# Eight sublayers on one core: quantised attention's preparation moved between engines and begun in the fourth sublayer's last slots

### What does this kernel compute?

```python
# C:  q = ln(q, qln_w, qln_b);  p = softmax(q @ k.T / sqrt(128))
# D:  scores = q @ k.T / sqrt(16), causal;  probs = softmax(scores)
#     h = rmsnorm(x);  gate = silu(h @ W_in.T + mod * (h @ A) @ B);  up = h @ W_up.T
#     x + (gate * up) @ W_down.T
# E, from x (normalised) and cond (the context):
q = (x @ Wq + bq).reshape(1, B * N, H, hd)
kv = (cond @ Wkv + bkv).reshape(1, -1, 2, H, hd)
k, v = (kv[:, :, 0], kv[:, :, 1])
q = _fq_sym(q * scale, axis=-1)   # s = max|x|/127; round(x/s)*s
k = _fq_sym(k, axis=-1)           # a scale for each key and head
v = _fq_sym(v, axis=2)            # a scale for each feature over ALL keys
attn = _fq_unsigned(softmax(q @ k.T), axis=-1)
out = (attn @ v) @ Wp + bp
```

### What was edited?

Three things change. In C and D the maxima are written as negatives by the reduction itself, and the multiplication behind it is gone; the softmax scale goes into q instead (in C into the per-head weight and bias of q, once; in D into the copy of q that ScalarE makes anyway). E's first two context batches are projected, and their k rounded, inside D: TensorE projects batch 0 behind the last step's last up projection and batch 1 at the start of the last slot, and VectorE rounds them ahead of the last addition to x. In E's preparation the two differences of each batch, the memsets and the scaled bias go from VectorE to GpSimd, TensorE no longer waits for x ahead of the context batches, and the queries' work keeps its place behind the first batch that is left.

```diff
@@ C_prepare
+            q_head = c_head.rearrange("p (a b) -> p a b", a=2)[:, :, 0:2]
+            ch.link(nc.vector.tensor_scalar(q_head, q_head, DC ** -0.5, None, ALU.mult))
@@ largest (C); maximum (D) is changed in the same way
-                ch.link(nc.vector.tensor_reduce(mx, heads4(SBANK), AX.X, ALU.max))
-                nc.vector.tensor_scalar(mx, mx, -DC ** -0.5, None, ALU.mult).then_inc(C_max.sem, 1)
+                nc.vector.tensor_reduce(mx, heads4(SBANK), AX.X, ALU.max, negate=True).then_inc(C_max.sem, 1)
@@ exps (C); exps (D) in the same way
-                    last = nc.scalar.activation(C_[g]["p"][:, h, :], PS[:, SBANK, h * P:(h + 1) * P], ACT.Exp, scale=DC ** -0.5,
+                    last = nc.scalar.activation(C_[g]["p"][:, h, :], PS[:, SBANK, h * P:(h + 1) * P], ACT.Exp,
@@ D_scalar slot
-                    nc.scalar.copy(D_qk[:, 0].rearrange("p t x -> p (t x)"), PS[:, 0:2, :].rearrange("p a b -> p (a b)")).then_inc(D_qcopied.sem, 1)
+                    nc.scalar.activation(D_qk[:, 0].rearrange("p t x -> p (t x)"), PS[:, 0:2, :].rearrange("p a b -> p (a b)"), ACT.Copy,
+                                         scale=DD ** -0.5).then_inc(D_qcopied.sem, 1)
@@ D_vector slot, behind product(f2, 3) and ahead of add(f2)
+                if f2 == STEPS - 1 and layers > 4:
+                    E_early_vector(dve, ch)
@@ D_tensor slot: at its start, ahead of down(f2, 2); and behind up(f, 3)
+                if f2 == STEPS - 1 and layers > 4:
+                    E_early_tensor(pe, 1)
...
+                if f == STEPS - 1 and layers > 4:
+                    E_early_tensor(pe, 0)
@@ E_project_kv and E_rounded_k are project_kv and rounded_k, moved out; new:
+        EARLY = G
+        def E_early_tensor(pe, b):
+            if b == 0:
+                pe.wait_ge(weights_in[4], weights_sent[4])
+            else:
+                pe.wait_ge(D_silus.sem, D_silus.at(STEPS - 1, CHUNKS - 1))
+            E_project_kv(pe, b)
+        def E_early_vector(dve, ch):
+            dve.wait_ge(weights_in[4], weights_sent[4])
+            for b in range(EARLY):
+                E_rounded_k(dve, ch, b)
@@ E_before_tensor
-            pe.wait_ge(x_done.sem, 4 * NB)
-            for b in range(NB + LAG):
+            for b in range(EARLY, NB + LAG):
                 if b < NB:
-                    project_kv(b)
+                    E_project_kv(pe, b)
                 if b >= LAG:
                     turn_kstack(b - LAG)
-                if b == 1:
+                if b == EARLY + 1:
+                    pe.wait_ge(x_done.sem, 4 * NB)
                     for g in range(G):
                         E_turn_x(pe, 0, g)
-                if b == 2:
+                if b == EARLY + 2:
                     for g in range(G):
                         E_project_q(pe, 0, g)
-                if b in (4, 5):
-                    E_turn_stack(pe, 0, b - 4)
+                if b == EARLY + 4:
+                    pe.wait_ge(E_cleared.sem, E_cleared.nth(0, 0))
+                if b in (EARLY + 4, EARLY + 5):
+                    E_turn_stack(pe, 0, b - EARLY - 4)
@@ E_before_vector: the memsets, the scaled bias, less_high and less_middle are gone, and
             norm_stats(ch, 0)
-            for b in range(NB + G):
-                if b < NB:
-                    rounded_k(b)
+            for b in range(EARLY, NB):
+                E_rounded_k(dve, ch, b)
                 if b == NB - 1:
                     nc.vector.tensor_reduce(E_vs[:, 1, :], E_v.rearrange("p b d -> p d b"), AX.X, ALU.max,
                                             apply_absolute_value=True).then_inc(E_vmax.sem, 1)
-                if b >= G:
-                    less_middle(b - G)
-                if 0 <= b - 1 < NB:
-                    less_high(b - 1)
-                if b == 0:
+                if b == EARLY:
                     E_normed_x(dve, 0)
...
@@ E_before_gpsimd (less_high and less_middle as they were, with nc.gpsimd)
-            norm_gpsimd(pool, ch, 0)
-            E_add_bias(pool, 0)
+            pool.wait_ge(D_up.sem, D_up.at(STEPS - 1, CHUNKS - 1))
+            for g in range(G):
+                ch.link(nc.gpsimd.memset(E_[g]["kstack"][:, :, 3, :], 0.0))
+                ch.link(nc.gpsimd.memset(E_[g]["stack"][:, :, 3, :], 0.0))
+                ch.link(nc.gpsimd.memset(E_[g]["qT"][ROWS:, :, :], 0.0))
+            ch.link(nc.gpsimd.memset(ones_b, 1.0))
+            for b in range(NB + 1):
+                if b < NB:
+                    less_high(b)
+                if b:
+                    less_middle(b - 1)
+                if b == 1:
+                    pool.wait_ge(D_down.sem, D_down.at(STEPS - 1))
+                    ch.wait(ch.n)
+                    ch.link(nc.gpsimd.memset(E_[0]["qT_odd"][0:ROWS, :, :], 0.0))
+                    ch.link(nc.gpsimd.memset(E_[1]["qT_odd"][0:ROWS, :, :], 0.0))
+                    pool.sem_inc(E_cleared.sem, 1)
+                    norm_gpsimd(pool, ch, 0)
             pool.wait_ge(E_vmax.sem, E_vmax.nth(0, 0))
             nc.gpsimd.partition_all_reduce(E_vs[:, 0, :], E_vs[:, 1, :], P, bass.bass_isa.ReduceOp.max).then_inc(E_vall, 1)
+            pool.wait_ge(weights_in[4], weights_sent[4])
+            ch.link(nc.gpsimd.tensor_scalar(E_bias[:, 3 * D:4 * D], E_bias[:, 3 * D:4 * D], gates[:, 0, 2:3], None, ALU.mult))
+            E_add_bias(pool, 0)
```

More of the change, by code:

```diff
@@ L1780, in exps @@
                     last = nc.scalar.activation(D_p[:, j, tt, :], PS[:, j, tt * P:(tt + 1) * P], ACT.Exp,
-                                                scale=DD ** -0.5, bias=small[:, g, m:m + 1], accum_out=small[:, g, 16 + m:17 + m])
+                                                bias=small[:, g, m:m + 1], accum_out=small[:, g, 16 + m:17 + m])
                 last.then_inc(D_exp.sem, 1)
@@ L2112, in program @@
         E_biased = follow(B_hq)
+        E_cleared = follow(B_hqT)
         E_vs_col = root[:, 0, 40:42]
@@ L2138, in program, with E_project_kv @@
         LAG = G + 1
-        def E_before_tensor(pe, ch):
-            def project_kv(b):
-                g = b % G
-                ctx_loaded(pe, b // G, g)
-                if b >= G:
[L2146 to L2149, removed]
+        EARLY = G
+        def E_project_kv(pe, b):
+            g = b % G
+            ctx_loaded(pe, b // G, g)
+            if b >= G:
+                pe.wait_ge(E_kvread.sem, E_kvread.nth(0, b - G))
+            for k in range(KC):
+                last = nc.tensor.matmul(bank(g, 0), ctxT[:, g, k, :], wE["kv"][:, k, :], start=k == 0, stop=k == KC - 1)
+            last.then_inc(E_kv.sem, 1)
+        def E_early_tensor(pe, b):
[4 more added lines that the diff above has]
+            E_project_kv(pe, b)
+        def E_before_tensor(pe, ch):
             def turn_kstack(b):
@@ L2213, in step_of @@
             ch.link(nc.vector.tensor_scalar(s, s, 1.0 / 127, least, ALU.mult, ALU.max))
-        def E_before_vector(dve, ch):
[L2217 to L2253, removed]
@@ new lines, in E_rounded_k @@
+        def E_rounded_k(dve, ch, b):
+            g = b % G
+            e = E_[g]
+            dve.wait_ge(E_kv.sem, E_kv.nth(0, b))
+            if b >= G:
+                dve.wait_ge(E_ku.sem, E_ku.nth(0, b - G))
+            nc.vector.tensor_tensor(E_v[:, b, :], bank(g, 0)[:, D:2 * D], E_bias[:, 2 * D:3 * D], ALU.add).then_inc(ctx_read[g], 1)
+            read = nc.vector.tensor_tensor(e["kt"], bank(g, 0)[:, 0:D], E_bias[:, D:2 * D], ALU.add)
+            read.then_inc(E_kvread.sem, 1)
+            dve.wait_ge(E_kvread.sem, E_kvread.nth(0, b))
+            s, r = root[:, g, 0:16], root[:, g, 16:32]
+            step_of(ch, e["kt"], s, 1e-8)
+            ch.link(nc.vector.reciprocal(r, s))
+            ch.link(nc.vector.tensor_tensor(heads16(e["kt"]), heads16(e["kt"]), over_d(r), ALU.mult))
+            ch.link(nc.vector.tensor_scalar(e["kt"], e["kt"], MAGIC, MAGIC, ALU.add, ALU.subtract))
+            nc.vector.tensor_tensor(heads16(e["kt"]), heads16(e["kt"]), over_d(s), ALU.mult).then_inc(E_kt.sem, 1)
@@ L2260, in E_before_vector @@
                                             apply_absolute_value=True).then_inc(E_vmax.sem, 1)
-                if b >= G:
-                    less_middle(b - G)
-                if 0 <= b - 1 < NB:
-                    less_high(b - 1)
-                if b == 0:
+                if b == EARLY:
                     E_normed_x(dve, 0)
-                if b == 2:
+                if b == EARLY + 2:
                     for g in range(G):
                         E_read_q(dve, 0, g)
-                if b in (3, 4):
-                    E_quantised_q(dve, ch, 0, b - 3)
-                    E_switch(ch, 0, b - 3)
+                if b in (EARLY + 3, EARLY + 4):
+                    E_quantised_q(dve, ch, 0, b - EARLY - 3)
+                    E_switch(ch, 0, b - EARLY - 3)
         def E_values(dve, ch):
@@ L2288, in E_before_gpsimd, with less_high, less_middle @@
         def E_before_gpsimd(pool, ch):
```

(17 more changed lines are left out.)

9 lines of the change are left out of this document (4 added, 5 removed).

### What did one profiled run look like?

The page is one execution under the profiler, slowest core; times in us unless marked ns, Lnnn a source line. Parts: engine busy times, 40 slices in busy tenths (PEclk is TensorE's granted clock), DMA queues, the critical chain, the costliest instruction groups (busy, mean ns, idle before and its releaser), DMA issues.

```text
span 1590.3 us, 26885 instructions
## 1 busy us (share of the span) xinstructions
PE 1272.9 (80%) x9108; PEld 917.8 (58%) x9108; DVE 1171.8 (74%) x2664; ACT 993.8 (62%) x2905; POOL 286.8 (18%) x369
## 2 busy tenths in 40 slices
PE   5775665589798898898799998567777777998898
PEld 4663443256566675676567776334444444886686
DVE  4776889788989989887543542889898898784353
ACT  2665776588787787885454660368888888332221
POOL 0001232244353343353000000000101000001000
PEclk7996786699999999999889999769898978996999
DMA  5300100100000000000700000000000000100000
GB/s 216 154 4 27 80 0 0 57 1 8 1 1 7 0 1 7 0 2 1 279 1 1 1 1 1 20 1 2 1 0 0 0 1 1 53 0 1 0 1 27
DMA packets 13585, 38.14 MB, mean 24 GB/s; under 512 B 2201, under 2 KB 8866, under 8 KB 10802
## 3 DMA queue, kind: packets, MB, share of 16 engines
q1 hardware_dynamic: 13490, 36.99, 6.2%
HBM read 35.94 MB, written 1.05 MB: 23 GB/s over the span
## 4 chain that ended last, share of the span: by engine, by line
DVE 41%; PE 40%; issue 8%; ACT 8%; POOL 1%; DVEq 0%; another core or an unknown queue 0%; DMA 0%; SPq 0%; ACTq 0%; POOLq 0%
DVE small L2534 8%; DVE work L2544 4%; PE PS L3111 3%; DVE work L1214 2%; PE PS L1944 2%; PE PS L1428 2%; PE PS L1975 2%; PE PS L1869 2%; DVE work L1226 2%; DVE work L1264 2%; DVE small L1248 1%; PE PS L3147 1%; ACT work L1410 1%; PE PS L1544 1%; PE PS L2764 1%
## 5 line engine op out<-in xcount | busy, mean ns | idle before, releaser
L2450 ACT ACTIVATE work<-PS,small 128x1024 f32<-128x1024 f32 x128 | 154.5, 1207 | 20.2 <-DVE small L2536 14.5
L2534 DVE TENSOR_REDUCE small<-PS 128x1 f32<-128x1024 f32 x128 | 155.6, 1216 | 6.0 <-PE PS L2361 5.2
L1319 POOL TENSOR_TENSOR small<-small,minus_half 128x4 f32<-128x4 f32 x96 | 103.5, 1078 | 254.5 <-ACT small L1360 254.5
L2381 PE MATMUL PS<-ident_b,work 128*128 128x128 bf16 x1024 | 91.1, 240 | 67.9 <-DVE work L2544 54.6
L1436 PE MATMUL PS<-late 128*128 128x512 f16 x384 | 101.7, 392 | 49.7 <-DVE work L1242 43.3
L1410 ACT ACTIVATE work<-PS,small 128x128 f32<-128x128 f32 x256 | 90.4, 365 | 44.1 <-DVE small L1249 43.1
L213 POOL TENSOR_TENSOR rstd<-moments,eps 128x1 f32<-128x1 f32 x56 | 13.8, 246 | 570.6 <-DVE moments L193 570.6
L2381 PEld LDWEIGHTS PS<-ident_b,work 128*128 128x128 bf16 x1024 | 66.8, 107 | 79.1 <-DVE work L2544 53.6
L2544 DVE TENSOR_SCALAR work<-work 128x1024 bf16<-128x1024 f32 x128 | 87.6, 684 | 13.1 <-ACT work L2450 11.0
L1436 PEld LDWEIGHTS PS<-late 128*128 128x128 f16 x384 | 36.0, 100 | 102.0 <-DVE work L1242 44.3
L2443 ACT COPY work<-PS 128x512 f32<-128x512 f32 x128 | 75.0, 586 | 30.7 <-PE PS L2381 30.4
(11 more groups left out here) (421 smaller groups left out, 3431.9 us busy)
## 6 DMA issues: line engine op xcount, KB each, us to landing
late<-in_C_proj SPq DMA_DIRECT2D x1, 4096.0 KB, 13.4
ctxT<-in_ctxT SPq DMA_DIRECT2D x24, 128.0 KB, 2.6
late<-in_C_q SPq DMA_DIRECT2D x1, 2048.0 KB, 8.0
late<-in_C_qx SPq DMA_DIRECT2D x1, 2048.0 KB, 12.6
late<-in_F_w SPq DMA_DIRECT2D x2, 1024.0 KB
late<-in_B_gate SPq DMA_DIRECT2D x1, 1024.0 KB, 8.3
late<-in_B_up SPq DMA_DIRECT2D x1, 1024.0 KB, 10.1
late<-in_B_down SPq DMA_DIRECT2D x1, 1024.0 KB, 12.1
```

The lines of the kernel that those rows point to most:

```text
L1319: return nc.gpsimd.tensor_tensor(rs, rs, minus_half[:, 0:4], ALU.pow)
L2381: last = nc.tensor.transpose(bank(g, 1).bitcast(BF16)[:, b * P:(b + 1) * P], E_[g]["pb"][:, b * P:(b + 1) * P], ident_b[:])
L2450: nc.scalar.activation(E_[g]["e"], banks(g, 2), ACT.Exp, scale=small[:, g, h:h + 1], bias=small[:, g, 48 + h:49 + h], accum_out=small[:, g ...
L2534: ch.link(nc.vector.tensor_reduce(small[:, g, 80:81], banks(g, 2), AX.X, ALU.max))
```

### What were the times without the change?

| what | value |
| --- | --- |
| median of 3 runs | 1593.32 us (1592.15 to 1593.4) |
| the profiled execution | 1592.09 us, its span 1590.3 us |
| TensorE, VectorE, ScalarE, GpSimd busy over the span | 80%, 74%, 62%, 18% |
| busy in 300 to 760 us (C), 460 us | TensorE 398.81, VectorE 398.97, ScalarE 353.76, GpSimd 190.86 us |
| busy in 770 to 940 us (D), 170 us | TensorE 153.50, VectorE 78.11, ScalarE 93.18 us |
| busy in 940 to 965 us (D's end), 25 us | TensorE 24.49, VectorE 6.00 us |
| busy in 1010 to 1050 us (E's preparation), 40 us | TensorE 18.40, VectorE 32.73, ScalarE 19.49, GpSimd 1.14 us; granted clock 0.65 |
| L1696, D's scaling of the maxima | 32 instructions, 5.4 us |
| L2148, E's projection of k and v | 32 instructions for 8 batches, 17.9 us |
| L2239 and L2244, two differences on VectorE in E | 8 each, 3.8 and 3.4 us |
| VectorE's memsets and scaled bias at E's start (L2247 to L2252) | in the chain from 987.66 to 991.24 us |

### Did it help?

The edit saved 1.2% of the run time.

| | before | after |
| --- | --- | --- |
| median | 1593.3 us (1592.15 to 1593.4, 4 runs) | 1575.6 us (1573.71 to 1576.41, 4 runs) |
| span of the profiled execution | 1590.3 us | 1573.1 us |

The ratio is 0.9882, with a 95% interval of 0.9861 to 0.9903: 17.7 us less, or 15.5 to 22.1 us by the interval. The forecast was 1574 us, within 1564 to 1584 us.

The account below looks back on a forecast made before the run. It took C as bound by VectorE and TensorE (both near 87% busy, chain also through ScalarE), D mostly by TensorE, E's preparation by VectorE. Savings of 8 + 1 + 10 = 19 us gave 1574 us, range 1564 to 1584 us.

Parts of the forecast that it names:

- C, 8 us from about half of the 64 multiplications: In C, dropping the 217 ns multiplications behind the maxima (13.9 us in all), about half on the chain, saves 8 us.
- D, 1 us: In D, where the chain is mostly TensorE, 1 us of the multiplication's 5.4 us was counted as saved.
- D's end, 3.6 us more for projecting E's first two context batches on a full TensorE: At D's end, full TensorE takes two more projections of some 1.8 us, adding 3.6 us to the path.
- The preparation, 14 us less, so 10 us net: E's preparation, 50.3 us from D's last down projection to first scores, shrinks about 14 us, 10 us net.
- The memsets: In E's preparation, memsets and bias leave VectorE, taking 3.6 us off it.
- The two differences of each key batch: In E's preparation, 7.2 us of differences leave VectorE; GpSimd needs about 620 ns for a difference of 128x256.
- the 3.58 us reduction for v: In E's preparation, this VectorE reduction no longer stands ahead of the last keys' differences.
- TensorE's order that held the third batch behind x: In E's preparation, the TensorE order holding the third batch behind x (996.74 us) goes as well.
- The early batches: Two batches of rounding, 2.8 us each, are gone from VectorE in E's preparation.

### Why was the prediction right?

The time fell by 17.7 us where 19 us were forecast. It has two causes of about the same size. One is the multiplication that is gone from C, the third sublayer's attention: with the maxima of C and of D (the fourth sublayer's feed-forward) changed alone the kernel took 1585.0 us against 1596.3 us before, and C itself became 11.9 us shorter (456.2 us on average in ten profiles without the multiplication, 468.2 us in four with it). The other is E's preparation in the fifth sublayer, which with its early batches gives 9.2 us net by the lengths of the stages; that part alone brought the kernel to 1586.0 us. That the forecast came within 1.3 us is in part luck: by the stages its term for C was too small, part of what it counted in the preparation gave nothing, and the stages sum to more than the whole time shows.

The steps of the prediction, in turn:

- **C, 8 us from about half of the 64 multiplications.** The mechanism held. By C's length the term was too small: 11.9 us for the 13.4 us by which VectorE's busy time fell, nearly nine tenths, or 9.6 us where TensorE's busy time was nearly the same (457.00 us in the kernel after, with TensorE busy for 402.97 us; 466.60 us with C's multiplication put back, with 405.04 us). By the whole time it is less certain: the kernel with C's multiplication put back took 1582.3 us, 7.1 us more than the one with D's put back, while both taken out alone gave 11.3 us. The half came from the share that the reduction ahead of it had in the chain of waits, 23 of its 43.8 us. That share counts only the route which the chain took last. VectorE was busy for 404.55 of C's 468.70 us; where the chain ran over TensorE or ScalarE, a shorter VectorE may have let those start sooner as well, which fits ScalarE's wait ahead of the exponentials (43.1 us before, 34.9 us after) but is not shown by a run of its own.
- **D, 1 us.** Nothing that can be measured: D's steps take 154.25 us with the multiplications and 154.05 us without them. TensorE was busy for 153.50 of the 170 us before D's end, so the multiplications were most likely hidden behind it.
- **D's end, 3.6 us more for projecting E's first two context batches on a full TensorE.** 3.4 us (66.6 to 70.0 us), at 1.72 and 1.73 us each on the chain. This held.
- **The preparation, 14 us less, so 10 us net.** To E's first scores it became 13.6 us shorter (51.0 us on average in three profiles with the old preparation, 37.4 us in five with the changed one), but 1.0 us came back behind them (10.1 to 11.1 us), so 9.2 us net with D's 3.4 us. The sum held, while its parts did not:
  - The memsets, moved to GpSimd and put at 3.6 us with a scaled bias, gave 4 us (with them back on VectorE the preparation took 41.4 us to E's first scores and the kernel 1580.5 us).
  - The two differences of each key batch, moved to GpSimd and counted as 7.2 us of VectorE's own time, gave nothing up to the last rounding of k, which ended 29.4 us after D with them on VectorE and 28.2 to 29.8 us with them on GpSimd; VectorE's instructions took 2.3 to 2.9 us longer beside GpSimd's and waited up to 1.2 us more. They gave 4 us behind it, as they no longer stood behind the 3.58 us reduction for v, which the prediction had named too.
  - TensorE's order that held the third batch behind x did not go but moved to the fifth batch, where VectorE waits 0.72 us in place of 1.11 us.
  - The early batches (E's first two context batches projected and rounded inside D), counted as two roundings of 2.8 us, gave nothing: without them the kernel took 1575.0 us, against 1575.6 and 1577.3 us. They brought the last rounding 5 us forward, paid 3.4 us for it on TensorE, and lost about 2 us because the queries' copies on ScalarE, whose place hangs on the first batch left, now fell in front of the last keys: from the last rounding to E's first scores it took 6.4 us without early batches, 8.0 to 8.9 us with them, and 6.1 us with them once those copies were put behind the last keys.
  - Memsets and differences make some 8 of the 10.8 us by which the preparation is shorter without early batches (40.2 us in place of 51.0 us); no run tells what the rest came from.

Not foreseen was what the maximum over partitions would do. GpSimd's timeline in the kernel before:

```profile
1030.16 1.14 POOL L2292 PARTITION_ALL_REDUCE E_vs<-E_vs  x1 [33.00 <-remote]
```

and after:

```profile
1010.55 0.67 POOL L2294 TENSOR_TENSOR work<-work 128x256 f32<-128x256 f32 x1 [2.08 <-ACT work L2204]
...
1015.16 0.67 POOL L2299 TENSOR_TENSOR work<-work 128x256 bf16<-128x256 f32 x1 [2.60 <-ACT work L2209]
1021.64 1.08 POOL L2320 PARTITION_ALL_REDUCE E_vs<-E_vs  x1 [5.81 <-issue]
1030.36 1.45 POOL L2322 TENSOR_SCALAR late<-late,gates 128x256 f32<-128x256 f32 x1 [7.64 <-issue]
```

Before, GpSimd had waited 33.00 us at this instruction and began 0.14 us after the reduction for v ended at 1030.02 us. After, it began 5.81 us behind GpSimd's last difference, which ended at 1015.83 us, with its input there since 1013.60 us. So the scaling of v waits for it, and the microsecond between first scores and first turned weights is lost there. In the variant with the differences on VectorE GpSimd again waited ahead of it:

```profile
1012.69 1.14 POOL L2319 PARTITION_ALL_REDUCE E_vs<-E_vs  x1 [28.89 <-DVE E_vs L2277]
1021.05 0.93 POOL L2321 TENSOR_SCALAR late<-late,gates 128x256 f32<-128x256 f32 x1 [7.22 <-issue]
```

It began 0.14 us after the reduction for v, and the microsecond was not lost (10.2 us in place of 10.8 to 11.3 us). The Trainium skill's page "GPSIMD Engine Reference", section "2.1 Instruction dispatch", says that the first call to a freshly loaded kernel pays a load of approximately 6 us, measured as 5.95 us, with no visible instruction. The trace agrees in size, 5.8 to 6.1 us in every profile here that has ordinary GpSimd instructions just ahead of it; that this time is such a load no trace shows. Where GpSimd had waited at the instruction, it began 0.14 us after its input.

The stages sum to more than the time: 11.9 + 0.2 + 9.2 = 21.3 us against 17.7 us. This lies within the interval of the whole (15.5 to 22.1 us), and the two halves alone summed to 21.6 us as well. In the first pair of profiles the stages that the change touches are 22.5 us shorter and the span 17.2 us; there two stretches took longer after the change whose code it leaves alone. One is the second sublayer, with 159.1 us in place of 154.9; a second profile of the kernel before had 160.7 us there, so that is scatter. The other is the last stretch. The kernel before, the sixth sublayer's last matmuls to the eighth's, with the granted clock behind the busy times:

```profile
1434.90:1565.00 130.10, 116.80 (x482) 92.13 (x481) 57.79 (x120) 36.86 (x90) 7.08 (x18) 0.90 0.00 1
```

the kernel after:

```profile
1415.00:1547.70 132.70, 119.39 (x481) 93.65 (x480) 57.79 (x120) 36.75 (x90) 7.08 (x18) 0.87 0.00 1
```

and the maxima alone:

```profile
1427.90:1558.10 130.20, 116.93 (x482) 92.10 (x482) 57.89 (x120) 36.89 (x90) 7.09 (x18) 0.90 0.00 1
```

The granted clock is a mean between its two levels of 1.2 and 2.4 GHz. The stretch took 130.0 to 130.2 us at a mean of 0.89 to 0.90, or 132.7 to 133.0 us at 0.87, and nothing between. Both profiles of the kernel after have the longer one, as have seven of its variants and one profile of the kernel before; the other profile of the kernel before has the shorter one, as have the maxima alone, the preparation alone, and the change with D's multiplication put back. So up to 3 us of the difference may lie there. Whether the change makes the lower clock more frequent in that stretch was not settled.

### What carries over to other kernels?

In a stage where engines hand work round in a loop, an instruction that leaves one of the busiest (VectorE was busy for 86% of C, TensorE for 87%) can be worth more than its share of the chain of waits: here 9.6 to 11.9 us of its 13.4 us by the length of the stage, 7 to 11 us by the whole time, where the share had given 8 us. When work is moved to an idle engine or begun early, look at the order of the other engines' instructions behind it: here the early start was lost to copies that slid in front of the last keys, and most of the offload's worth lay in not standing behind a long reduction. An instruction such as GpSimd's maximum over partitions, which began 0.14 us after its input as long as GpSimd waited at it, can cost nearly 6 us more once ordinary GpSimd work runs right up to it.

### What did the runs show of the hardware?

GpSimd took 5.8 to 6.1 us to begin its maximum over partitions behind ordinary instructions, and another 6.7 to 7.7 us from that maximum's end to its next ordinary instruction (7.64 us in the kernel after), which waited for nothing that the profile shows.

VectorE's instructions took longer beside GpSimd's. In VectorE's timeline of the kernel after, the same two instructions with and without a GpSimd instruction beside them:

```profile
973.51 0.46 DVE L2233 TENSOR_SCALAR root<-root 128x16 f32<-128x16 f32 x1
...
978.61 0.18 DVE L2233 TENSOR_SCALAR root<-root 128x16 f32<-128x16 f32 x1
...
997.49 0.64 DVE L2249 TENSOR_SCALAR work<-work 128x256 f32<-128x256 f32 x1
...
1003.78 0.29 DVE L2249 TENSOR_SCALAR work<-work 128x256 f32<-128x256 f32 x1
```

and GpSimd's at those times:

```profile
972.99 0.95 POOL L2305 MEMSET work<- 64x1024 bf16 x1
...
997.22 0.76 POOL L2299 TENSOR_TENSOR work<-work 128x256 bf16<-128x256 f32 x1 [0.54 <-ACT work L2209]
```

The scaling L2233 took 0.46 us and ended at 973.97 us beside a GpSimd memset that ended at 973.94 us, and 0.18 us alone; the rounding L2249 took 0.64 us and ended at 998.13 us beside a difference that ended at 997.98 us, and 0.29 us alone. Summed over the preparation up to the last rounding, VectorE's instructions took 2.3 to 3.0 us more than the shortest of their form with GpSimd at work (the kernel after and the variants with its preparation), and 0.3 us with the differences on VectorE. The Trainium skill's page "SBUF — State Buffer", section "SBUF: two separate sides", says that VectorE, in a two-port mode or with two inputs in SBUF against a GpSimd instruction that reads SBUF, and GpSimd share a port pair as an exclusive lock, which whichever starts first holds for its whole instruction. The ends of these instructions agree with it; no trace shows in which mode VectorE's instructions ran.
